# Routing-table steps moved to PSUM operands and spread over more shared-expert units; ScalarE spreads the conditions

### Which function is being tuned?

```python
# layer 0, I = 512: two skill experts for each row, and one shared expert for all rows
w, sel = top_k(softmax(cond), 2); w = w / w.sum()
x = x + sum_e w_e * down_e(gelu(x @ gate_e) * (x @ up_e)) + shared_down(gelu(x @ sh_gate) * (x @ sh_up))
# layer 1, hidden 256: the one expert argmax(cond) of each row, with biases
x = x + (silu(x @ up_e + b) * (x @ gate_e + b)) @ down_e + b
# layer 2: each row's own matrix, a sum of 8 masked weights with factors cond
x = x + einsum('bnt,bot->bno', x, einsum('bg,got->bot', cond, weight * mask)) + bias
# layer 3: a base product and 8 LoRA experts of rank 16, weighted by cond
x = x + x @ W_base + b_base + 2 * lora
```

### What does the change do?

Intermediate tables of the routing steps move from `arena` (SBUF) into free columns of PSUM bank 7, so that most of these VectorE instructions read or write PSUM with one operand; some instructions are split in two for it, and the sum over experts is written twice, once to SBUF and once to PSUM. ScalarE copies the row of indices (`iota_q`, 288 columns) to PSUM bank 6, behind its third gelu, and takes over the spreading of the conditions, behind its fifth. The rounding to bfloat16 is written once instead of twice. VectorE does the routing groups with two units between most of them where there was one; `place` goes from behind unit 15 to behind unit 20 on TensorE, `tables` from behind unit 15 to behind unit 21 on VectorE, and the masking and splitting of the layer 2 weights moves closer to the end of the shared expert. No number of the result's computation changes in kind.

```diff
--- before.py
+++ after.py
@@ -201,21 +201,32 @@
         max1, max2, diff, expd, den = (temp(1) for _ in range(5))
         idx, chosen = temp(2), temp(2)
         cand, flip, rest, prod = (temp(E) for _ in range(4))
+        iota_ps = ps[:, M_BANK, 0:NE * BT]
+        banked = [2 * P + B]
+
+        def in_bank(cols, dt=F32):
+            v = ps[:, M_BANK + 1, banked[0]:banked[0] + cols]
+            banked[0] += cols
+            assert banked[0] <= BANK
+            return v if dt == F32 else v.bitcast(dt)
+
         onehot, smaller = temp(2 * E), temp(2 * E)
         w12 = temp(2)
         count_sb = temp(4 * E)
-        cnt_up, cnt_pad = temp(2 * E).bitcast(I32), temp(2 * E).bitcast(I32)
-        cnt_full = temp(E).bitcast(I32)
-        cnt_half = temp(E)
+        rank_2, pairs = in_bank(E), in_bank(E)
+        cnt_up, cnt_full, cnt_pad_l1 = in_bank(2 * E, I32), in_bank(E, I32), in_bank(E, I32)
+        cnt_pad = temp(E).bitcast(I32)
+        cnt_half = in_bank(E)
         terms = temp(10 * E)
-        sums = temp(10)
-        limit, base, twice, own_less, past, in_full, moved = (temp(n) for n in (1, 1, 2, 2, 2, 2, 2))
+        sums, sums_ps = temp(10), in_bank(10)
+        limit, twice, own_less, past, in_full = (in_bank(n) for n in (1, 2, 2, 2, 2))
+        base, moved = temp(1), temp(2)
+        remains_ps = [in_bank(E) for _ in range(2)]
         pos = temp(3)
         place_w = [temp(QK), temp(QK)]
         cols_sum = temp(QK + QL, 1)
         cond_rep = temp(P)
-        y_parts = temp(PARTS * E)
-        y_bf = temp(E).bitcast(BF16)[:, 0:E]
+        y_bf = temp(PARTS * E // 2).bitcast(BF16)
         y_rep = temp(KP)
 
         x_loaded = [sem(f"x_loaded{t}") for t in range(SH_T)]
@@ -239,6 +250,8 @@
         down_split = sem("down_split")
         gap_ready = sem("gap_ready")
         gap_exp = sem("gap_exp")
+        cond_split = sem("cond_split")
+        iota_moved = sem("iota_moved")
         choice_ready = sem("choice_ready")
         counts_done = sem("counts_done")
         counts_read = sem("counts_read")
@@ -525,9 +538,22 @@
                 nc.scalar.activation(wide_act[:, j, :], ps[:, G_BANK + 2 * j, :],
                                      ACT.Gelu_apprx_tanh).then_inc(act_done, 2)
 
+            def spread_cond():
+                nc.scalar.activation(cond_rep.rearrange("p (e r) -> p e r", r=R),
+                                     logits[:].unsqueeze(2).to_broadcast([P, E, R]), ACT.Copy)
+                act.wait_ge(cond_split, 1)
+                nc.scalar.activation(y_rep[:, 0:KP - 1].rearrange("p (j i g) -> p j i g", j=PARTS, i=PARTS),
+                                     y_bf.rearrange("p (j g) -> p j g", j=PARTS).unsqueeze(2).to_broadcast(
+                                         [P, PARTS, PARTS, E]), ACT.Copy).then_inc(choice_ready, 1)
+
             def tile_shared(t, j):
                 for c in range(C0):
                     gelu_shared(t * C0 + c, c % 2)
+                    if (t, c) == (0, 2):
+                        act.wait_ge(consts_made, 3)
+                        nc.scalar.activation(iota_ps, iota_q, ACT.Copy).then_inc(iota_moved, 1)
+                    if (t, c) == (1, 0):
+                        spread_cond()
                     if c == 1:
                         round_x(t + 1, 1 - j)
 
@@ -745,28 +771,20 @@
 
             def split_cond(n):
 
-                source, remains = (logits[:], rest, flip)[n], (rest, flip, None)[n]
-                part = y_parts[:, bass.ts(n, E)]
-                step(V.tensor_copy(y_bf, source))
-                step(V.tensor_copy(part, y_bf))
+                source, remains = (logits[:], *remains_ps)[n], (*remains_ps, None)[n]
+                part = y_bf[:, bass.ts(n, E)]
+                ins = V.tensor_copy(part, source)
                 if remains is not None:
+                    step(ins)
                     step(V.tensor_tensor(remains, source, part, ALU.subtract))
-
-            def spread_cond():
-
-                V.tensor_copy(cond_rep.rearrange("p (e r) -> p e r", r=R),
-                              logits[:].unsqueeze(2).to_broadcast([P, E, R]))
-                V.memset(y_rep[:, KP - 1:KP], 1.0)
-                V.tensor_copy(y_rep[:, 0:KP - 1].rearrange("p (j i g) -> p j i g", j=PARTS, i=PARTS),
-                              y_parts.rearrange("p (j g) -> p j g", j=PARTS).unsqueeze(2).to_broadcast(
-                                  [P, PARTS, PARTS, E])).then_inc(choice_ready, 1)
+                return ins
 
             def weigh():
 
                 dve.wait_ge(gap_exp, 1)
                 step(V.tensor_scalar(den, expd, 1.0, None, ALU.add))
                 step(V.reciprocal(w12[:, 0:1], den))
-                V.tensor_tensor(w12[:, 1:2], w12[:, 0:1], expd, ALU.mult)
+                V.tensor_scalar(w12[:, 1:2], expd, w12[:, 0:1], None, ALU.mult)
 
             counts = ps[:, M_BANK + 1, :]
 
@@ -781,59 +799,63 @@
 
                 dve.wait_ge(counts_read, 1)
 
-                for n in (1, 3):
-                    ins = V.tensor_tensor(count_sb[:, bass.ts(n, E)], count_sb[:, bass.ts(n, E)],
-                                          count_sb[:, 2 * E:3 * E], ALU.add)
-                step(ins)
-
-                step(V.tensor_scalar(cnt_up, count_sb[:, 2 * E:4 * E], float(BT - 1), None, ALU.add))
+                V.tensor_tensor(rank_2, count_sb[:, E:2 * E], counts[:, 2 * E:3 * E], ALU.add)
+                step(V.tensor_tensor(pairs, count_sb[:, 3 * E:4 * E], counts[:, 2 * E:3 * E], ALU.add))
+
+                V.tensor_scalar(cnt_up[:, 0:E], counts[:, 2 * E:3 * E], float(BT - 1), None, ALU.add)
+                step(V.tensor_scalar(cnt_up[:, E:2 * E], pairs, float(BT - 1), None, ALU.add))
                 V.tensor_scalar(cnt_full, cnt_up[:, E:2 * E], -BK, None, ALU.bitwise_and)
-                step(V.tensor_scalar(cnt_pad, cnt_up, -BT, None, ALU.bitwise_and))
+                V.tensor_scalar(cnt_pad_l1, cnt_up[:, 0:E], -BT, None, ALU.bitwise_and)
+                step(V.tensor_scalar(cnt_pad, cnt_up[:, E:2 * E], -BT, None, ALU.bitwise_and))
 
             pair = "p (k e) -> p k e"
             rank, own, less_full, less_half = (sums[:, 2 * n:2 * n + 2] for n in range(4))
-            less_l1, full = sums[:, 8:9], sums[:, 9:10]
+            own_ps, less_full_ps, less_half_ps = (sums_ps[:, 2 * n:2 * n + 2] for n in range(1, 4))
+            full, less_l1_ps = sums[:, 9:10], sums_ps[:, 8:9]
 
             def count_terms():
 
                 both = cnt_full.unsqueeze(1).to_broadcast([P, 2, E])
-                V.tensor_tensor(cnt_half, cnt_pad[:, E:2 * E], cnt_full, ALU.subtract)
-                V.tensor_tensor(terms[:, 0:2 * E], count_sb[:, 0:2 * E], onehot, ALU.mult)
+                V.tensor_tensor(cnt_half, cnt_pad, cnt_full, ALU.subtract)
+                V.tensor_tensor(terms[:, 0:E], counts[:, 0:E], oh[0], ALU.mult)
+                V.tensor_tensor(terms[:, E:2 * E], rank_2, oh[1], ALU.mult)
                 V.tensor_tensor(terms[:, 2 * E:4 * E].rearrange(pair, e=E), both, onehot.rearrange(pair, e=E), ALU.mult)
                 V.tensor_tensor(terms[:, 4 * E:6 * E].rearrange(pair, e=E), both, smaller.rearrange(pair, e=E), ALU.mult)
-                step(V.tensor_tensor(terms[:, 8 * E:9 * E], cnt_pad[:, 0:E], sm[0], ALU.mult))
+                step(V.tensor_tensor(terms[:, 8 * E:9 * E], cnt_pad_l1, sm[0], ALU.mult))
                 V.tensor_copy(terms[:, 9 * E:10 * E], cnt_full)
                 step(V.tensor_tensor(terms[:, 6 * E:8 * E].rearrange(pair, e=E),
                                      cnt_half.unsqueeze(1).to_broadcast([P, 2, E]), smaller.rearrange(pair, e=E), ALU.mult))
+                V.tensor_reduce(sums_ps, terms.rearrange("p (n e) -> p n e", e=E), AX_X, ALU.add)
                 step(V.tensor_reduce(sums, terms.rearrange("p (n e) -> p n e", e=E), AX_X, ALU.add))
 
             def set_positions():
 
                 V.tensor_scalar(limit, full, float(2 * B), 0.5, ALU.max, ALU.mult)
                 V.tensor_scalar(twice, less_half, 2.0, full, ALU.mult, ALU.add)
-                V.tensor_tensor(own_less, own, less_full, ALU.add)
-                V.tensor_tensor(past, rank, own, ALU.subtract)
-                V.tensor_tensor(in_full, rank, less_full, ALU.add)
-                step(V.tensor_tensor(pos[:, 2:3], rank[:, 0:1], less_l1, ALU.add))
+                V.tensor_tensor(own_less, own, less_full_ps, ALU.add)
+                V.tensor_tensor(past, rank, own_ps, ALU.subtract)
+                V.tensor_tensor(in_full, rank, less_full_ps, ALU.add)
+                step(V.tensor_tensor(pos[:, 2:3], rank[:, 0:1], less_l1_ps, ALU.add))
                 step(V.scalar_tensor_tensor(base, full, 0.5, limit, ALU.mult, ALU.add))
                 step(V.scalar_tensor_tensor(moved, less_half, base, twice, ALU.add, ALU.min))
                 step(V.tensor_tensor(moved, moved, own_less, ALU.subtract))
                 step(V.scalar_tensor_tensor(moved, past, 0.0, moved, ALU.is_ge, ALU.mult))
```

(66 more changed lines are left out.)

### What did one profiled run look like?

How to read it: one execution, slowest core, us unless ns; L and a number is a source line. 1 busy time by engine, 2 the same in 40 slices (tenths; PEclk the granted TensorE clock), 3 DMA queues, 4 the chain that set the end, 5 groups by cost and what they waited for, 6 DMA issues and landing times.

```text
span 353.2 us, 10330 instructions
## 1 busy us (share of the span) xinstructions
PE 339.6 (96%) x2494; PEld 304.2 (86%) x2494; DVE 291.6 (83%) x828; ACT 225.3 (64%) x528; POOL 202.5 (57%) x566
## 2 busy tenths in 40 slices
PE   7999699999999999999999999999989999999996
PEld 6776468887989999999999999999989999997774
DVE  5999998899687888888888888889767988985554
ACT  5323123335567777777777777777578888867773
POOL 5555356779434777777777777776165552006530
DMA  7999000004000000000000000001640000000113
GB/s 236 432 405 411 6 0 2 2 0 96 0 3 0 4 1 0 0 0 0 0 0 0 0 0 0 0 0 41 141 91 1 0 0 0 0 0 6 59 61 119
DMA packets 7106, 18.68 MB, mean 53 GB/s; under 512 B 3813, under 2 KB 4197, under 8 KB 6629
## 3 DMA queue, kind: packets, MB, share of 16 engines
q1 hardware_dynamic: 6798, 18.05, 14.8%
q10 hardware_dynamic: 288, 0.39, 0.3%
HBM read 15.52 MB, written 2.92 MB: 52 GB/s over the span
## 4 chain that ended last, share of the span: by engine, by line
PE 78%; DVE 13%; POOL 3%; issue 3%; POOLq 1%; DMA 1%; ACT 0%; DVEq 0%
PE ps L1309 16%; PE ps L1256 9%; PE ps L1299 9%; PE ps L1300 9%; PE ps L1301 9%; PE ps L1263 4%; DVE hid_buf L859 4%; PE ps L1279 3%; DVE hid_hi L862 2%; PE ps L1405 2%; PE ps L1349 2%; PE ps L1290 2%; POOL hid_lo L402 2%; PE ps L1180 1%; PE ps L1182 1%
## 5 line engine op out<-in xcount | busy, mean ns | idle before, releaser
L1309 PE MATMUL ps<-hid_buf,slot_down 128*128 128x256 f32 x256 | 75.8, 379 | 0.0
L944 DVE TENSOR_TENSOR hid_buf<-ps,act_buf 128x256 f32<-128x256 f32 x142 | 56.1, 413 | 23.0 <-ACT act_buf L560 21.2
L402 POOL TENSOR_TENSOR hid_lo<-hid_buf,hid_hi 128x512 fp32r<-128x512 f32 x32 | 46.6, 1455 | 29.8 <-DVE hid_hi L862 29.8
L560 ACT ACTIVATE act_buf<-ps 128x256 f32<-128x256 f32 x142 | 50.6, 377 | 16.9 <-PE ps L1301 7.7
L525 ACT ACTIVATE act_buf<-ps 128x512 f32<-128x512 f32 x32 | 19.1, 598 | 51.2 <-PE ps L1182 51.2
L1299 PE MATMUL ps<-x_hi,slot_hi 128*128 128x256 f32 x128 | 47.5, 371 | 0.8 <-DVE slot_lo L938 0.8
L1299 PE MATMUL ps<-x_hi,shared_hi 128*128 128x256 f32 x128 | 47.8, 374 | 0.0
L966 DVE SCALAR_TENSOR_TENSOR x<-ps,w_skill,x 128x32 f32 x256 | 45.3, 234 | 0.4 <-PE ps L1309 0.4
L421 POOL COPY slot_x<-arena 128x32 f32 x196 | 45.1, 277 | 0.2 <-issue 0.2
L431 POOL TENSOR_TENSOR x_lo<-slot_x,x_hi 128x256 fp32r<-128x256 f32 x32 | 23.9, 746 | 37.2 <-ACT x_hi L540 37.2
L1256 PE MATMUL ps<-late,slots 128*128 (+1 forms) x304 | 41.9, 282 | 1.6 <-POOL late L478 1.4
(11 more groups left out here) (216 smaller groups left out, 879.0 us busy)
## 6 DMA issues: line engine op xcount, KB each, us to landing
skill_gu<-in_skill_gate_up_dram SPq DMA_DIRECT2D x1, 4096.0 KB, 17.1
l_w<-in_l_dram SPq DMA_DIRECT2D x1, 3092.0 KB, 27.8
skill_gu<-masked_weight SPq DMA_DIRECT2D x3, 768.0 KB
arena<-in_x_dram SPq DMA_DIRECT2D x8, 256.0 KB, 5.8
arena<-in_skill_down_dram SPq DMA_DIRECT2D x1, 2048.0 KB, 21.3
out_dram<-l_w SPq DMA_DIRECT2D x7, 256.0 KB, 2.0
masked_weight<-arena SPq DMA_DIRECT2D x1, 768.0 KB, 5.0
arena<-in_l_dram SPq DMA_DIRECT2D x1, 576.0 KB, 8.0
```

What stands on the lines that cost most here:

```text
L402: nc.gpsimd.tensor_tensor(hid_lo[:, j, :], wide_hid[:, j, :], hid_hi[:, j, :].bitcast(F32), ALU.subtract).then_inc(hid_split, 1)
L560: nc.scalar.activation(act_buf[:, q, :], ps[:, G_BANK + q, 0:UNIT], ACT.Gelu_apprx_tanh).then_inc(act_done, 1)
L944: V.tensor_tensor(hid_buf[:, q, :], ps[:, G_BANK + q, UNIT:2 * UNIT], act_buf[:, q, :], ALU.mult).then_inc(hid_ready, 1)
L1309: T.matmul(ps[:, Y_BANK + 1 - j, 0:KC], slot_dn[j][:, bass.ts(c, D)], hid_buf[:, c, :], start=c == 0, stop=c == C0 - 1).then_inc(dn_done, 1)
```

### What were the times without the change?

| | us |
|---|---|
| median of 3 runs | 356.95 (355.11 to 357.19) |
| the profiled execution, its time | 354.88 |
| its span in the trace | 353.2 |

### Faster or slower?

Faster: a run takes 0.69% less time than it did.

| | before | after |
|---|---|---|
| median | 356.06 us (355.11 to 357.60, 15 runs) | 353.16 us (352.41 to 356.17, 15 runs) |
| ratio | | 0.9931, 95% interval 0.9913 to 0.9950 |
| profiled execution: time, span | 354.88, 353.2 | 353.04, 351.3 |
| start of unit 0, 17, 21, 31 on VectorE | 10.32, 55.13, 63.29, 84.62 | 11.16, 47.63, 57.08, 82.74 |

A forecast was written before the change was run, and what follows sets the result against it. VectorE, held behind GpSimd, was taken to set the pace where routing lies between shared expert units, TensorE later. 8.3 us lost there minus 1.5 us of costs gave about 7 us gained: 350.0 us, range 347.0 to 354.0.

The forecast's parts named there:

- small SBUF steps are held by GpSimd, and a PSUM operand frees them: Shared expert routing on VectorE: ten small SBUF steps wait for GpSimd, about 1 us each; PSUM operands free nearly all.
- the front: Units 2 to 17 of the shared expert: 41.5 us, of which about 8.3 us were lost, agreeing with ten holds.
- 1.5 us for all costs: Charge for some six added small steps, slower PSUM operands, and tables and layer 2 weights packed into the last ten units.
- what could make the kernel slower: Shared expert: PSUM output alone frees no step, and 1.8 us of tables overfill the end: 361 us; slower given 0.04.

### Why the direction was right and the size wrong

**What decided the outcome.** A hold is meant here as follows: a step of VectorE begins while GpSimd's instruction runs, and lasts until that one has ended. The change does two things that pull against each other. Its new instructions end the holds, by operands in PSUM and by work that goes to ScalarE or is left out. They are worth 1.6%: with all of them, but every group except the rounding of the conditions at its old unit, the kernel took 349.5 us, ratio 0.984 to the kernel before. Of these parts alone, the indices in PSUM gave 0.4% (353.5 us) and the spread and single rounding of the conditions 0.8% (352.6 us), the latter in part by ended holds too. The new plan of units costs part of that again: with the whole change the ratio is 0.993, and the new plan alone, put into the kernel before, made it 1.2% slower (358.45 us). The cause of the loss is that the preparation of the layer 2 weights moved into the last units of the shared expert, where the tables had also been put, and where VectorE had no room.

**Right: small SBUF steps are held by GpSimd, and a PSUM operand frees them.** A 128x72 comparison took 1.32 us beside GpSimd before and 0.34 us inside a GpSimd instruction after. Moving the indices to PSUM alone took 2.6 us out of the three units concerned, and the kernel became 1.4 us faster, as TensorE's own work then took 1.0 us back. The Trainium skill says in "SBUF — State Buffer", section "Who interferes with whom", that a VectorE instruction with two SBUF inputs contends with a GpSimd instruction that reads SBUF, that one in a mode with both ports contends with GpSimd too, and that whichever comes first has the shared ports for its whole instruction while the other waits. The trace agrees: in the kernel before the held steps end within 0.1 us of GpSimd's instruction of 1.29 to 1.58 us, whatever their size.

**Roughly right: the front.** The prediction gave 8.3 us as lost between units 2 and 17. With the plan of before and the new instructions this stretch fell from 41.5 to 34.5 us, so by 6.9; in the changed kernel it fell by 8.8, of which 1.3 is only placing work that moved behind it (units 17 to 21: 9.45 us instead of 8.16), so by 7.5. That is somewhat less than forecast. Part of the holds did pass on: the rounding of the product (`hid_hi`), 0.43 us when free, took 2.2 us more than that in the 15 units of the changed kernel, against 1.0 in the kernel before.

**Wrong: 1.5 us for all costs.** The prediction saw that the tables and the layer 2 weights were packed into the last ten units, where VectorE had under 1 us to spare, and named this as what could make the kernel slower, but charged 1.5 us for it and for all other costs. The trace gives 4.3 us for units 21 to 31 alone (25.66 instead of 21.33) and 1.3 us for the start (unit 2 begins at 14.96 instead of 13.66), so 5.6 us in place of 1.5. The forecast was 350.0 us; the measured 353.2 lies inside its range of 347 to 354, but the gain is less than half of the 7 us forecast. The sum of the two traces closes: 8.8 - 1.3 (placing) - 4.3 - 1.3 = 1.9 us, the difference of the spans 353.2 and 351.3; behind unit 31 both kernels take 268.6 us.

**What the 4.3 us are.** VectorE's extra time in these ten units: the tables 1.75 us, the mask 1.2 us (both stood ahead of unit 21 before), and 1.9 us of new holds, since the cast of the layer 2 weights took 1.78 us instead of 0.68 and the subtraction 2.03 instead of 1.22. That is 4.9 us, against somewhat under 1 us of slack. The first two could be read before the run: the tables and the mask alone are 3.0 us of VectorE time in a stretch with under 1 us to spare, so at least 2 us, already more than the 1.5 for everything. The new holds could not be read off, but they could have been named as a risk: the prediction counted holds only as something that the change removes, while instructions that were moved could, and did, run into new ones. Ahead of this stretch VectorE stands idle for 2.4 us, waiting for the gate and up products of unit 21, which are queued behind the placing matmuls, and nothing had been left to fill it.

**That it was the layer 2 weights was shown by moving only them.** Back at their old units, with all else as changed, units 21 to 31 took 22.4 us and the kernel 351.5 us (349.2 and 350.4 in the two runs whose mean granted clock was 1.00, against 352.4 to 353.2 for such runs of the changed kernel). That returns 3.3 of the 4.3 us. By this sum the last 1.1 us would belong to the tables, which is not shown, since they were not moved alone; with every group of the plan back the stretch took 21.3 us, as before. Leaving out the mask and one subtraction, 3.24 us of VectorE time, shortened the same units by 2.86 us and gave 350.3 us.

**The start.** Rounding and first subtraction of the conditions now stand ahead of unit 0, about 0.46 us, and the second pair between units 1 and 2, 0.45 us; the prediction had no term for the start. A wait of 0.66 us for the load of the down weights, which the kernel before doesn't have in its profiled run, moved the steps behind it by about 0.5 us. Two of the experiments with the same start don't have this wait in their profiled runs, but there the granted clock fell to about 0.5 between 12 and 14 us, and unit 2 began as late (15.13 and 14.96). So how much of the 1.3 us belongs to the change was not shown.

### What carries over to other kernels?

Before work is spread over later stages, add up the engine's work in the stage that receives it and set it against the pace of the engine that limits there; freeing an engine in one stage doesn't make room in another. Two engines that lock each other out are a matter of who begins first: whatever moves an SBUF-only instruction by some tenths of a microsecond can make or end a hold of over 1 us, so count holds at the new place too. When a change has an operand part and a placement part, time them apart; here the new instructions at the old places gained more than twice as much (1.6%) as with the new places (0.7%).

### What did the runs show of the hardware beyond that?

**A shift of 0.2 us decides over 1 us.** With one small copy fewer ahead of it, a subtraction of 128x8 that began 0.06 us before GpSimd's instruction took 0.17 us; in the kernel before, 0.15 us behind GpSimd's begin, it took 1.18 us.

**PSUM operands cost small steps nothing, and long ones little.** Steps of 8 or 16 columns took 0.15 to 0.17 us with either operand. The comparison of 284 columns went from 0.42 to 0.56 us with its input in PSUM. The Trainium skill, "VectorE: DVE Perf Modes", section "Why PSUM operands drop a tier", says that a PSUM operand rules out the mode that reads one tensor through both SBUF ports; the longer duration agrees.

**The granted clock fell behind some pauses of TensorE and not behind others.** In the profiled run with the layer 2 weights moved back TensorE finished its first four gate and up products early and then waited 1.77 us for VectorE. The windows of 2 us that follow (wall time, busy time and instructions of PE, PEld, DVE, ACT and POOL, granted clock, DMA share, GB/s):

```profile
10.00:12.00 2.00, 0.63 (x2) 0.59 (x3) 1.80 (x9) 0.12 (x1) 0.14 (x1) 0.92 1.03 346
12.00:14.00 2.00, 2.00 (x6) 1.51 (x6) 1.97 (x4) 0.90 (x2) 1.64 (x2) 0.50 1.25 535
14.00:16.00 2.00, 2.00 (x8) 1.58 (x7) 1.11 (x5) 0.00 (x0) 1.17 (x1) 0.72 0.95 410
```

The granted clock falls to 0.50, the 1.2 GHz level, and matmuls of 512 columns stand 0.43 us apart instead of 0.23. The same followed a pause of 1.76 us in the run with less layer 2 work (0.51 from 12 to 14 us). In the profiled run of the changed kernel the pause was 1.21 us and the clock stayed at 1.00. Later in the run with the weights moved back TensorE waited 2.08 us ahead of 260.28 us, and the clock fell to 0.50 again; at the same place of the run with less layer 2 work it waited 1.78 us and the clock stayed at 1.00.

Of the 15 runs of the changed kernel those with a mean granted clock of 1.00 took 352.4 to 353.2 us, those with 0.994 or 0.995 354.0 to 354.7 us, and one with 0.989 356.2 us. The early pause is not new with the change: in the profiled run of the kernel before with only the new units, whose start is unchanged, it was 1.35 us. In the profiled run of the kernel before it is missing; there the matmuls stand 0.43 us apart until 10.4 us, though the rows give a granted clock of 1.00, and the first four products are done only after VectorE has written the first of its own. Whether the change makes the falls more frequent is open: the kernel before also had runs at 0.995.
